# The softmax normalisation of an attention block, split and emitted with the next block

## The edit

A block's end is split. ScalarE copies the unnormalised context from PSUM to SBUF, while VectorE takes both reciprocals and then casts both. Spreading the reciprocals, copying them and multiplying are emitted at the start of the next block, ahead of its first scores; the multiply now works on the context in SBUF. The spreading writes the two context banks of PSUM instead of score banks, so the first scores no longer wait for VectorE's copies; the first context matmul does. The row of bf16 reciprocals alternates between two buffers.

```diff
+        def rcb_row(g, head):
+            t = self.SQS if g % 2 == 0 else self.OSTG
+            return t[0:1, head * 512:(head + 1) * 512]
+
+        def emit_tail_pe(g):
+            gi, h0, h1, jj = g
+            if on("tensor"):
+                self.wge("rc", base_rc + 2 * (gi + 1))
+                self.wge("cev", base_cev + 2 * (gi + 1))
+                INC(eng.matmul(PS[:, 2048:2560], self.ONESR[0:1, :], rcb_row(gi, 0),
+                               start=True, stop=True), "rb", 1)
+                INC(eng.matmul(PS[:, 2560:3072], self.ONESR[0:1, :], rcb_row(gi, 1),
+                               start=True, stop=True), "rb", 1)
...
+        def emit_tail_dve(g):
+            gi, h0, h1, jj = g
+            d0 = self.arena(self.U1, h0)[:, jj * 512:(jj + 1) * 512]
+            d1 = self.arena(self.U1, h1)[:, jj * 512:(jj + 1) * 512]
+            if on("vector"):
+                self.wge("rb", base_rb + 2 * (gi + 1))
+                INC(eng.tensor_copy(RBS[:, 0, :], PS[:, 2048:2560]), "rbe", 1)
+                INC(eng.tensor_copy(RBS[:, 1, :], PS[:, 2560:3072]), "rbe", 1)
+                self.wge("rbe", self.C["rbe"])
+                self.wge("cev", base_cev + 2 * (gi + 1))
+                eng.tensor_mul(d0, d0, RBS[:, 0, :])
+                INC(eng.tensor_mul(d1, d1, RBS[:, 1, :]), "nmm", 1)
...
@@ emit_scores, kc == 0
-                            if idx >= 1:
-                                self.wge("rbe", base_rbe + 2 * idx)
@@ before the first scores of a block
+                if pend is not None:
+                    emit_tail_pe(pend)
+                    emit_tail_dve(pend)
                 emit_scores(0)
                 if kcn > 1:
                     emit_scores(1)
@@ the first sum and context matmuls of a block
                             self.wge("rc", base_rc + 2 * idx)
                             self.wge("cev", base_cev + 2 * idx)
+                            self.wge("rbe", base_rbe + 2 * idx)
@@ the end of a block
+                if on("scalar"):
+                    self.wge("vdn", base_vdn + 2 * kcn)
+                    INC(eng.copy(d0, PS[:, 2048:2560]), "cev", 1)
+                    INC(eng.copy(d1, PS[:, 2560:3072]), "cev", 1)
...
                 if on("vector"):
                     self.wge("vdn", base_vdn + 2 * kcn)
                     INC(eng.reciprocal(rc0, PS[0:1, 3072:3584]), "chn", 1)
-                    self.wge("chn", self.C["chn"])
-                    INC(eng.tensor_copy(RCB[0:1, 0:512], rc0), "rc", 1)
                     INC(eng.reciprocal(rc1, PS[0:1, 3584:4096]), "chn", 1)
                     self.wge("chn", self.C["chn"])
-                    INC(eng.tensor_copy(RCB[0:1, 512:1024], rc1), "rc", 1)
+                    INC(eng.tensor_copy(rcb_row(idx, 0), rc0), "rc", 1)
+                    INC(eng.tensor_copy(rcb_row(idx, 1), rc1), "rc", 1)
...
-                if on("tensor"):
-                    self.wge("rc", base_rc + 2 * (idx + 1))
-                    INC(eng.matmul(PS[:, 0:512], self.ONESR[0:1, :], RCB[0:1, 0:512],
-                                   start=True, stop=True), "rb", 1)
-                    INC(eng.matmul(PS[:, 1536:2048], self.ONESR[0:1, :], RCB[0:1, 512:1024],
-                                   start=True, stop=True), "rb", 1)
...
-                    self.wge("rb", self.C["rb"])
-                    INC(eng.tensor_copy(RBS[:, 0, :], PS[:, 0:512]), "rbe", 1)
-                    INC(eng.tensor_copy(RBS[:, 1, :], PS[:, 1536:2048]), "rbe", 1)
-                    self.wge("rbe", self.C["rbe"])
-                    INC(eng.tensor_mul(d0, PS[:, 2048:2560], RBS[:, 0, :]), "cev", 1)
-                    INC(eng.tensor_mul(d1, PS[:, 2560:3072], RBS[:, 1, :]), "cev", 1)
...
+                pend = (idx, h0, h1, jj)
                 idx += 1
+        emit_tail_pe(pend)
+        emit_tail_dve(pend)
```

More of the change, by code:

```diff
@@ L571, in p3 @@
         base_rbe = self.C["rbe"]
+        base_csp = self.C["csp"]
         sc_tot = []
+        pend = None
+        def rcb_row(g, head):
[10 more added lines that the diff above has]
+                               start=True, stop=True), "rb", 1)
+            else:
+                INC(None, "rb", 1)
+                INC(None, "rb", 1)
+        def emit_tail_dve(g):
[10 more added lines that the diff above has]
+                INC(eng.tensor_mul(d1, d1, RBS[:, 1, :]), "nmm", 1)
+            else:
+                INC(None, "rbe", 1)
+                INC(None, "rbe", 1)
+                INC(None, "nmm", 1)
+            if H == 0:
+                if on("sync"):
+                    self.wge("nmm", self.C["nmm"])
+                    INC(eng.dma_start(self.ctx0_sp[h0, :, jj * 512:(jj + 1) * 512], d0),
+                        "csp", 16)
+                    INC(eng.dma_start(self.ctx0_sp[h1, :, jj * 512:(jj + 1) * 512], d1),
+                        "csp", 16)
+                else:
+                    INC(None, "csp", 16)
+                    INC(None, "csp", 16)
         idx = 0
@@ L666, in p3 @@
                 sc_tot.append(self.C["sc"])
+                d0 = self.arena(self.U1, h0)[:, jj * 512:(jj + 1) * 512]
+                d1 = self.arena(self.U1, h1)[:, jj * 512:(jj + 1) * 512]
+                if on("scalar"):
+                    self.wge("vdn", base_vdn + 2 * kcn)
+                    INC(eng.copy(d0, PS[:, 2048:2560]), "cev", 1)
+                    INC(eng.copy(d1, PS[:, 2560:3072]), "cev", 1)
+                else:
+                    INC(None, "cev", 1)
+                    INC(None, "cev", 1)
                 rc0 = ROWS[0:1, 0:512]
@@ L678, in p3 @@
                 else:
                     INC(None, "chn", 1)
-                    INC(None, "rc", 1)
                     INC(None, "chn", 1)
                     INC(None, "rc", 1)
-                if on("tensor"):
-                    self.wge("rc", base_rc + 2 * (idx + 1))
-                    INC(eng.matmul(PS[:, 0:512], self.ONESR[0:1, :], RCB[0:1, 0:512],
-                                   start=True, stop=True), "rb", 1)
-                    INC(eng.matmul(PS[:, 1536:2048], self.ONESR[0:1, :], RCB[0:1, 512:1024],
-                                   start=True, stop=True), "rb", 1)
-                else:
-                    INC(None, "rb", 1)
-                    INC(None, "rb", 1)
@@ L692, in p3 @@
-                d0 = self.arena(self.U1, h0)[:, jj * 512:(jj + 1) * 512]
-                d1 = self.arena(self.U1, h1)[:, jj * 512:(jj + 1) * 512]
-                if on("vector"):
-                    self.wge("rb", self.C["rb"])
-                    INC(eng.tensor_copy(RBS[:, 0, :], PS[:, 0:512]), "rbe", 1)
-                    INC(eng.tensor_copy(RBS[:, 1, :], PS[:, 1536:2048]), "rbe", 1)
-                    self.wge("rbe", self.C["rbe"])
-                    INC(eng.tensor_mul(d0, PS[:, 2048:2560], RBS[:, 0, :]), "cev", 1)
-                    INC(eng.tensor_mul(d1, PS[:, 2560:3072], RBS[:, 1, :]), "cev", 1)
[L701 to L715, removed]
+                    INC(None, "rc", 1)
```

## The computation

```python
def attn(x):                       # 32 heads of 128, 8 kv heads, S = 2048
    q, k, v = x @ Wq, x @ Wk, x @ Wv       # split into heads; k, v shared by 4 heads
    q, k = rope(q), rope(k)
    scores = where(causal, q @ k.T / sqrt(128), -inf)
    return softmax(scores) @ v @ Wo        # heads concatenated
def ffn(x):
    xa = einsum('bsd,erd->ebsr', x, A)
    return x @ W.T + bias + einsum('ebsr,eor,e->bso', xa, Bf, coeffs * scales)
x = x + attn(layernorm(x))
x = x + ffn(layernorm(x))
```

## Baseline

| what | value |
|---|---|
| time, median of 2 runs | 6813.3 us (6745.87 to 6880.73) |
| the profiled execution's own time | 6421.82 us |
| its span, slowest core | 6420.3 us |
| TensorE matmul busy | 4720.4 us (74%) |
| VectorE busy | 2078.4 us (32%) |
| ScalarE busy | 1200.1 us (19%) |
| GpSimd busy | 384.9 us (6%) |
| mean granted TensorE clock of the 8 cores | 0.846 to 0.864 |

### One profiled run, no edit

The page is one execution under the profiler, slowest core; times in us unless marked ns, Lnnn a source line. Parts: engine busy times, 40 slices in busy tenths (PEclk is TensorE's granted clock), DMA queues, the critical chain, the costliest instruction groups (busy, mean ns, idle before and its releaser), DMA issues.

```text
span 6420.3 us, 49865 instructions; the slowest of 8 cores (6384.4 to 6420.3 us)
## 1 busy us (share of the span) xinstructions
PE 4720.4 (74%) x19274; PEld 1917.4 (30%) x19656; DVE 2078.4 (32%) x2001; ACT 1200.1 (19%) x1224; POOL 384.9 (6%) x366
## 2 busy tenths in 40 slices
PE   4499995444442999976656666699998343899999
PEld 0144431111110444422222222344443001444444
DVE  1555514555525455323443344000000324000000
ACT  4011112222240111124434443000000340000000
POOL 0011100000000111100000000100000000000000
PEclk6799997766655999988888888899999556999999
DMA  4488760000032888620000000666665231667675
GB/s 122 46 91 91 82 59 19 21 20 20 20 96 28 90 91 89 67 26 7 7 9 7 7 8 4 134 118 113 113 113 114 82 105 17 101 109 113 105 114 99
DMA packets 758101, 429.61 MB, mean 67 GB/s; under 512 B 685760, under 2 KB 693984, under 8 KB 757616
## 3 DMA queue, kind: packets, MB, share of 16 engines
q0 software_dynamic: 684144, 199.88, 30.9%
q1 hardware_dynamic: 73728, 226.53, 11.8%
HBM read 506.56 MB, written 92.27 MB: 93 GB/s over the span
## 4 chain that ended last, share of the span: by engine, by line
PE 65%; DVE 18%; DMA 7%; ACT 6%; issue 3%; POOL 0%; DVEq 0%; ACTq 0%; SPq 0%; POOLq 0%
PE PS L410 10%; PE PS L409 9%; PE PS L772 7%; PE PS L881 7%; PE PS L880 7%; PE PS L771 7%; DVE ROWS L672 3%; DVE ROWS L675 3%; ACT SCB L643 3%; PE PS L656 3%; DVE U L326 2%; DVE U L324 2%; PE PS L657 2%; PE PS L614 2%; PE PS L660 2%
## 5 line engine op out<-in xcount | busy, mean ns | idle before, releaser
L410 PE MATMUL PS<-U,WS 128*128 128x512 bf16 x3072 | 1175.7, 383 | 211.1 <-DMA WS<-wq 203.8
L409 PE MATMUL PS<-U,WS 128*128 128x512 bf16 x2944 | 1127.7, 383 | 3.4 <-DMA WS<-wq 3.1
L643 ACT ACTIVATE SCB<-PS,NEGB 128x1024 bf16<-128x1024 f32 x640 | 707.6, 1114 | 1307.8 <-PE PS L614 821.7
L772 PE MATMUL PS<-U,WS 128*128 128x512 bf16 x2048 | 777.7, 380 | 52.9 <-DMA WS<-wo 48.6
L881 PE MATMUL PS<-U,WS 128*128 128x512 bf16 x2048 | 777.6, 380 | 4.3
L880 PE MATMUL PS<-U,WS 128*128 128x512 bf16 x1966 | 746.6, 380 | 16.8 <-DMA BFT<-bf_r 16.8
L771 PE MATMUL PS<-U,WS 128*128 128x512 bf16 x1966 | 746.4, 380 | 0.0
L409 PEld LDWEIGHTS PS<-U,WS 128*128 128x128 bf16 x3072 | 302.6, 99 | 604.3 <-issue 257.6
L656 PE MATMUL PS<-SCB,ONES 128*128 128x512 bf16 x621 | 265.4, 427 | 263.9 <-ACT SCB L643 245.1
L629 DVE TENSOR_TENSOR PS<-PS,MSK 128x512 f32<-128x512 f32 x256 | 178.9, 699 | 812.1 <-PE PS L614 811.9
L410 PEld LDWEIGHTS PS<-U,WS 128*128 128x128 bf16 x3072 | 302.9, 99 | 358.7 <-issue 12.5
(11 more groups left out here) (127 smaller groups left out, 4559.2 us busy)
## 6 DMA issues: line engine op xcount, KB each, us to landing
XST<-x_fm SPq DMA_DIRECT2D x128, 512.0 KB, 4.8
WS<-wq POOLq DMA_DIRECT2D x64, 1024.0 KB, 13.7
XST<-xprime SPq DMA_DIRECT2D x128, 512.0 KB, 5.2
WS<-wo POOLq DMA_DIRECT2D x32, 1024.0 KB, 16.5
xprime<-U SPq DMA_DIRECT2D x64, 512.0 KB, 3.5
WS<-wf POOLq DMA_DIRECT2D x32, 1024.0 KB, 15.0
out_fm<-U SPq DMA_DIRECT2D x64, 512.0 KB, 3.9
q_spill<-OSTG SPq DMA_DIRECT2D x64, 256.0 KB, 5.3
```

The lines of the kernel that those rows point to most:

```text
L409: eng.matmul(region[:, 0:512], lhsT, ln[:, 0:512], start=st, stop=sp)
L410: mmi = eng.matmul(region[:, 512:1024], lhsT, ln[:, 512:1024], start=st, stop=sp)
L643: INC(eng.activation(SCB[:, (kc % 2) * 1024:(kc % 2 + 1) * 1024], region(kc), AF.Exp, bias=NEGB[:, 0:1], scale=1.0), "exp", 1)
L772: mmi = eng.matmul(region[:, 512:1024], lhsT, rhs[:, 512:1024], start=st, stop=sp)
```

## On the chip

| | before | with the change |
|---|---|---|
| time, median | 6805.83 us (10 runs) | 6659.47 us (11 runs) |
| the profiled execution's own time | 6421.82 us | 6338.48 us |
| its span, slowest core | 6420.3 us | 6336.9 us |
| both attention phases, mean of 8 cores | 1986.3 us | 1901.6 us |

The account below looks back on a forecast made before the run. TensorE was taken to stand still during a serial chain at each block's end. Gains of 76, 10 and 13 us, about 100 us or 1.5%, took 6813.3 us to 6710 us; range 6570 to 6800 us.

Parts of the forecast that it names:

- The large wait for the reciprocals stays: At a block's end, TensorE's 506.0 us wait for the reciprocals' casts stays, as spreading still stands directly ahead of the next scores.
- The copies' wait goes, and the exponential covers its new place: First scores stop waiting for VectorE's copies; the first context matmul's wait is covered: 1.59 us in 48 of 64 blocks, 76 us.
- The 16 blocks that open with masked chunks: Blocks whose mask adds stand behind VectorE's copies and multiplies: 0.6 us each from multiplies out of SBUF, 10 us, an estimate.
- Casting after both reciprocals: At a block's end, this order hides part of a 0.42 us cast: about 0.2 us a block, 13 us.
- Moving the context to ScalarE and the multiplies to SBUF: At a block's end, this takes work that was already off TensorE's path; no separate gain was given.
- TensorE's clock could rise earlier and add to the gain, or stay low and make a loss: After a block's end: further 0.6 us a block passes 2% (chance 0.18), or some 320 us lost, near 7040 us (0.07).

## Review

### Why the prediction was right

The forecast was 6710 us from 6813.3 us, a gain of 1.5%, added up as about 100 us; the measured gain is 1.6% (ratio 0.9842, interval 0.9768 to 0.9916), and the median 6659.47 us. In the traces the attention phases got 84.7 us shorter, 1.3% of the profiled 6421.82 us. So the mechanism was right and the sum some 15 us too large; that 1.5% stands so near 1.6%, and 6710 us within 51 us of the median, is partly luck, as the medians differ by 146.4 us and the attention phases explain 84.7 us. The main cause of the gain is one wait of TensorE that went away: the next block's first scores used to wait for VectorE to copy the spread reciprocals out of PSUM, since the spreading had written score banks. The scores followed the spreading after 2.58 us before and follow it after 0.97 us now, 100 us in all over the 62 steps from one block to the next within a half (31 in each). With the change in place and this wait alone put back, the ratio to the kernel before was 0.9987 (0.9922 to 1.0051), and the attention phases took 1968.7 us, against 1986.3 us before and 1901.6 us with the change.

- *The large wait for the reciprocals stays.* Right. Emitting the tail "with the next block" moved it in the source only; in TensorE's order it still stands between the last context matmul and the next scores. TensorE waited 506.0 us for it before and 498.0 us after. With the second reciprocal left out the attention phases fell by 203.6 us, 3.28 us for each of 62 steps.
- *The copies' wait goes, and the exponential covers its new place: 1.59 us in each of 48 blocks, 76 us.* Right. The step from spreading to scores fell by 1.61 us, and the first exponential and the first sum matmul gave back 0.13 us of it. The rest of a block moved by between 0.63 us shorter and 0.47 us longer, by kind of block (see the clock below), 0.2 us in all. Blocks of 8 chunks fell from 29.05 to 27.55 us.
- *The 16 blocks that open with masked chunks gain 0.6 us each from multiplies out of SBUF, 0.8 us with the casts.* Roughly right: 0.60 us, of which 0.43 us is the multiplies and 0.11 us the casts. Their scores also come 1.60 us earlier, but the exponential then waits 1.18 us longer, because the mask adds stand behind the copies and multiplies in VectorE's order. From the spreading to the exponential it was 5.09 us before and 4.66 us after, and 5.10 us with the scores freed and the multiplies left in PSUM. The 0.6 us was an estimate without a working.
- *Casting after both reciprocals saves 0.2 us a block, 13 us.* Mis-sized: 0.12 us, 7.6 us in all.
- *Left out of the sum:* the first sum matmul got one more wait, and starts 0.11 us later after the exponential, 6.7 us. This and the casts make 12 us of the difference between the terms of the sum (76 + 10 + 13 us) and the 84.7 us of the traces.
- *Moving the context to ScalarE and the multiplies to SBUF takes work that was already off TensorE's path.* True of the old order, not of the new. In the kernel before with only the spreading moved to the denominator banks, which are free by then, the attention phases gained 58.5 us and not 84.7 us: with the scores earlier, the multiplies out of PSUM ended after the exponential and the first sum matmul waited 55.0 us for them. With the context copied by ScalarE and multiplied in SBUF, that second wait is gone.
- *TensorE's clock could rise earlier and add to the gain, or stay low and make a loss.* Neither, on balance. After a block's end the granted clock is 0.50 of full speed, the 1.2 GHz level, and later 1.00 again; before it fell TensorE had stood still for 7.77 us:

```profile
3822.00:3831.00 9.00, 6.23 (x26) 2.07 (x24) 5.19 (x8) 4.92 (x5) 1.07 (x2) 1.00 0.03 10
3840.00:3849.00 9.00, 7.83 (x18) 2.36 (x19) 2.14 (x5) 3.23 (x3) 0.00 (x0) 0.50 0.01 2
3849.00:3858.00 9.00, 8.60 (x38) 3.30 (x38) 0.00 (x0) 6.71 (x7) 0.00 (x0) 1.00 0.00 0
```

  The rows are stretches of the changed kernel before and after the same block's end: start and end, length, busy us (and instructions) of TensorE, its weight load, VectorE, ScalarE and GpSimd, granted clock, DMA share, GB/s. Counted from the spreading, the first matmul at the full rate (a record under 0.45 us) came earlier in all four kinds of block, by 0.2 to 2.8 us. But the scores came 1.6 us earlier too, and counted from them it came 6.19 us later in blocks of 12 chunks (7.37 us before), 7.75 us in blocks of 16 (6.61 us), 7.61 us in blocks of 8 (7.22 us) and 10.36 us in the masked ones (8.97 us). From the first sum matmul on, blocks of 12 got 0.63 us shorter and blocks of 16 got 0.47 us longer, and over all kinds 2.8 us remain.

The Trainium skill, "Perfetto Trace Analysis", section "Matmuls", says that independent matmul groups should rotate through different PSUM banks, so that the evacuation of one overlaps the next group's matmuls. The traces agree: with the spreading in other banks than the scores, VectorE's 1.37 us of copies ran beside the scores.

### What to carry to other kernels

Look for small helper results that sit in the banks that the next unit's first matmuls need: putting them in banks that are needed later moves the wait under work that is there anyway, at a small price (here one more wait, 0.11 us a block). It gains nothing where the work above the wait is itself held up by the same engine, as in the masked blocks. Then look at which wait ends last in the new place, since work that was off the path before can come onto it. Emitting a tail later in the source moves nothing off an engine's path unless independent instructions of that engine come ahead of it.

### What the runs showed of the hardware that was not expected

- A wait that is already satisfied is not free on TensorE. In the changed kernel the four semaphore instructions ahead of the first sum matmul ran at 3843.566, 3843.672, 3843.778 and 3843.884 us; there were three before, at the same pitch of 0.106 us. The one wait more shows as the 0.11 us by which that matmul starts later; with that wait moved back to the scores, the matmul started as early as before (1.48 to 1.50 us after the exponential).
- The reciprocal of 512 values on one partition took 3.346 us, a cast of the same row 0.415 us.
- The multiply of 128x512 took 0.692 us out of PSUM with one f32 operand, and 0.426 us with all operands bf16 in SBUF; type and place changed together, so their shares are not known. The Trainium skill, "VectorE: DVE Perf Modes", section "What auto-detection actually checks", says that the engine takes a faster mode if every tensor is 16-bit with step ±1. The traces agree as to the direction.
- How TensorE's clock came back after a pause changed with small shifts of the pattern: the first full-rate matmul came between 5.79 and 10.53 us after the first scores, by kind of block and kernel. What sets this was not tested.
